# The passage from attention to the experts: route weights turned in one transpose and read back as rows, the bias product moved behind a layer, ScalarE and the route loads reordered

## The chip, the cores and the metric

One core of one Trainium2 chip. The metric is the device time of one execution in microseconds; the number compared is the median of several runs of the same kernel. TensorE, VectorE, ScalarE, GpSimd and SyncE each work through a queue of their own and wait for each other on semaphores. Only SyncE issues DMAs in this kernel.

## What is computed

The input is 16 images of 128 channels and 1024 pixels. A normalization over the channels, a linear-attention block and a residual come first; then a second normalization per pixel and a dense mixture of 8 experts, each of three layers, whose outputs are summed with weights that depend on the pixel alone and are the same for all images:

```python
x = x + conv_attention(_ln_c(x))            # per image, softmax over the pixels of k
t = _to_tokens(x)                           # (16, 1024 pixels, 128)
n = _ln_t(t)
feat = mean(n, axis=0)                      # over the 16 images
w = softmax(feat @ Wr + br, axis=-1)        # route weights: (1024 pixels, 8 experts)
h = relu(bn(einsum('bfd,edh->bfeh', n, W1) + b1))
h = relu(bn(einsum('bfeh,ehk->bfek', h, W2) + b2))
y = einsum('bfeh,ehd->bfed', h, Wo) + bo
t = t + einsum('bfed,fe->bfd', y, w)
```

The sum over the experts of `bo` (with a part of the second layer's shift folded in) times the route weights is the same for all images. The kernel computes it once, as the "bias product", and adds it to each image.

## The kernel before, in words

**Two phases.** The first loops over the 16 images (lines up to 600): attention, residual, second normalization, and the sum of the normalized images into `feat`. The second loops over 128 slots, one for each pair of image and expert: slot s is image s // 8 and expert s % 8. Between them lies a hand-written passage, in which the last image is finished, the route weights are made, and the first slots already run.

**A slot.** All tiles are 128 partitions by 1024 pixels. Weights and activations are split into a high and a low part, and each layer is a block of six matmuls of 512 columns (high by high, low by high, high by low, for two halves; `layer`, L594). For slot s:

- L1(s): layer 1 on TensorE, into the banks z1[s % 2]; `h1_high(s)` on ScalarE (L853): relu and high part; `h1_low(s)` on VectorE (L1081): low part.
- L2(s): layer 2 into z2; `weigh(s)` on VectorE (L1102): shift, relu and route weight of the expert, into the ring h2w of four tiles; `h2_high(s)` on ScalarE (L872); `h2_low(s)` on GpSimd (L1278).
- L3(s): layer 3, added up over the eight experts of an image in the banks y, for which the profile writes psum like for all banks.

In the steady loop TensorE's order in slot s is L1(s), L2(s-1), L3(s-4). L2(s-1) waits until weigh(s-2) has emptied z2.

**The banks.** `p_tok` and z2 are the same two banks, `p_chan` and y too, `p_k` is z1[0], `p_late` is z1[1].

**The passage, before.** The logits of the route weights are 8 narrow products with `wr_sb` (L702), then a softmax in small steps on VectorE and ScalarE, which ends in `route` (L1155), pixels on the partitions, [128, chunk, expert]. TensorE then, in this order:

1. turns `route` with 8 transposes (each gives 8 experts by 128 pixels) into y; ScalarE copies this to `routeT` (8 x 1024, L913);
2. makes three "spreads" for experts 0, 1, 2: 8 transposes each, of one column of `route` broadcast over 128, which give the weight of each pixel on all partitions. They go into p_late, p_k and p_tok. Spread 2 waits until z2_out(3) (L858) has moved z2 away;
3. bias product: `bo_full` by `routeT`, two matmuls into y that the trace shows as four (L717);
4. L2(4), which waits until `keep_spread(2)` (L865) has copied spread 2 out of z2's banks to `route_all`; L1(5), L3(4) (which waits until the bias product has been copied out of y, L918), L1(6), L3(5), L2(5), L3(6), and from there the slots, which start with L1(7), L2(6).

ScalarE: move_rows (L827), z2_out(3), the copy to `routeT`, h2_high(0), keep_spread(2), keep_spread(0), bias copy, h2_high(1), keep_spread(1), h1_high(5), h2_high(2), h2_high(3), then the slots with h1_high(6), h2_high(4), and so on. VectorE: h1_low(4), weigh(0), weigh(1) (both read the weights from the spreads in PSUM), weigh(2), weigh(4), h1_low(5), weigh(3), then h1_low(6), weigh(5). GpSimd: xs_lo, h2_low(0) to h2_low(3), then h2_low(4). weigh(2) and weigh(3) read both operands from SBUF; later ones read z2 in PSUM.

SyncE stores `routeT` to memory (L347), waits, and loads the rows of experts 3 to 7 in that order, each broadcast to 128 partitions (512 KB, L350); behind these stand the loads of the next image.

A wait counts what was done: L2(6) wants six weighings done, which is the one of expert 5 in VectorE's order; L3(s) wants the low parts up to s - 4.

Of the kernel before, what the change touches and what calls it, by code (L numbers as in the profile page):

```python
# [32 lines left out]
CHUNKS = PIXELS // 128  # L33
HEADS, HEAD_DIM = 8, 32
LATENT = HEADS * HEAD_DIM
EXPERTS, HIDDEN = 8, 128
# [18 lines left out]
def at(t, n):  # L55

    return isinstance(t, int) and t == n

def metaformer_kernel(nc, x, w_qkv, w_out, b_out, Wr, br, W1, W2, Wo, small, bo, ident_in, heads_in, out):  # L60
# [16 lines left out]
    SPREAD = 3  # L77
# [8 lines left out]
    with ExitStack() as ctx:  # L86
        def sb(name, shape, dt=F32):
            return ctx.enter_context(nc.sbuf_tensor(name, shape, dt))

        def sem(name):  # L90
            return ctx.enter_context(nc.semaphore(name))
# [138 lines left out]
        grown = sb("grown", [128, CHUNKS, EXPERTS])  # L230
        total = sb("total", [128, CHUNKS])
        share = sb("share", [128, CHUNKS])
        route = sb("route", [128, CHUNKS, EXPERTS])
        routeT = sb("routeT", [EXPERTS, PIXELS])
        bias_out = x1T[:].rearrange("p n c -> p (n c)")
        sb("spacer_experts", [128, 72])
        xs_in = [sb(f"xs_in{p}", [C, PIXELS]) for p in range(2)]
# [18 lines left out]
        out_stored = [sem(f"out_stored{p}") for p in range(2)]  # L256
        turned, feat_moved, logits_done, step_done = sem("turned"), sem("feat_moved"), sem("logits_done"), sem("step_done")
        grown_done, route_done, routeT_done, routeT_moved = sem("grown_done"), sem("route_done"), sem("routeT_done"), sem("routeT_moved")
        spread, spread_moved = sem("spread"), [sem(f"spread_moved{e}") for e in range(SPREAD)]
        bias_done, bias_moved, feat_most_moved = sem("bias_done"), sem("bias_moved"), sem("feat_most_moved")  # L260
        l1_done, l2_done, l3_done = sem("l1_done"), sem("l2_done"), sem("l3_done")
# [19 lines left out]
        def exists(s):  # L281
            return not isinstance(s, int) or 0 <= s < SLOTS
# [4 lines left out]
        def _(sp):  # L287
# [56 lines left out]
                    sp.dma_start(x1_dram[IMAGES - 1], x_res[1][:]).then_inc(x1_stored[1], 16)  # L344

            sp.wait_ge(routeT_moved, 1)
            sp.dma_start(route_dram, routeT[:]).then_inc(route_stored, 16)  # L347
            sp.wait_ge(route_stored, 16)
            for e in range(SPREAD, EXPERTS):
                sp.dma_start(route_all[:, e, :], route_dram[e:e + 1, :].to_broadcast([128, PIXELS])).then_inc(route_loaded[e], 16)  # L350
            for p in range(2):
                sp.wait_ge(x1_stored[p], 16 * (IMAGES // 2))
# [27 lines left out]
        def _(pe):  # L380
# [158 lines left out]
            def turn(dst, chunk):  # L539

                return turn_part(dst, 128, chunk)

            def turn_part(dst, rows, chunk, first=0, last=CHUNKS):
                for n in range(first, last):
                    mm = pe.transpose(dst[0:rows, 128 * n:128 * (n + 1)], chunk(n), ident[:])  # L545
                return mm
# [157 lines left out]
            turn_rows(IMAGES - 1)  # L704
            layer2(3, 3)
            pe.wait_ge(route_done, 1)
            turn_part(p_chan, EXPERTS, lambda n: route[:, n, :]).then_inc(routeT_done, 1)

            pe.wait_ge(rows_moved, IMAGES)
            turn(p_late, lambda n: route[:, n, 0:1].to_broadcast([128, 128])).then_inc(spread, 1)  # L710
            pe.wait_ge(h1_lo_done, 5)
            turn(p_k, lambda n: route[:, n, 1:2].to_broadcast([128, 128])).then_inc(spread, 1)
            pe.wait_ge(z2_moved, EARLY)
            turn(p_tok, lambda n: route[:, n, 2:3].to_broadcast([128, 128])).then_inc(spread, 1)
            pe.wait_ge(routeT_moved, 1)
            for n in range(2):
                mm = pe.matmul(y[:, BANK * n:BANK * (n + 1)], bo_full[:], routeT[:, BANK * n:BANK * (n + 1)], start=True, stop=True)  # L717
            mm.then_inc(bias_done, 1)
            pe.wait_ge(spread_moved[2], 1)
            layer2(4, 4)  # L720
            pe.wait_ge(spread_moved[0], 1)
            layer1_into(p_late, 5)
            layer3(4, 4, 0)
# [17 lines left out]
        def _(act):  # L741
# [113 lines left out]
            def z2_out(s):  # L855

                act.wait_ge(l2_done, s + 1)
                nc.scalar.copy(z2_early[s], z2).then_inc(z2_moved, 1)  # L858
# [49 lines left out]
            act.wait_ge(step_done, 3)  # L908
            nc.scalar.activation(grown[:].rearrange("p n e -> p (n e)"), shifted[:].rearrange("p n e -> p (n e)"), ACT.Exp).then_inc(grown_done, 1)
            move_rows(IMAGES - 1, 1)  # L910
            z2_out(3)
            act.wait_ge(routeT_done, 1)
            nc.scalar.copy(routeT[:], y[0:EXPERTS, :]).then_inc(routeT_moved, 1)  # L913
            h2_high(0, 0)
            keep_spread(2, p_tok)
            keep_spread(0, p_late)
            act.wait_ge(bias_done, 1)
            nc.scalar.copy(bias_out, y).then_inc(bias_moved, 1)  # L918
            h2_high(1, 1)
            keep_spread(1, p_k)  # L920
            h1_high(5, 5)
            h2_high(2, 2)
            h2_high(3, 3)

            def slot(s, k, image):
                if exists(s):
                    h1_high(s, k)
                if exists(s - 2):
                    h2_high(s - 2, k - 2)
                if k % EXPERTS == 4 and exists(s + EXPERTS):  # L930

                    p = 1 - k // EXPERTS
                    act.wait_ge(xs_made, image + 2)
                    wait(act, l1_done, s - 4)
                    nc.scalar.copy(xs_hi[p][:], xs_in[p][:]).then_inc(xs_hi_done, 1)
# [4 lines left out]
        def _(dve):  # L940
# [177 lines left out]
            for j in range(2):  # L1118
# [33 lines left out]
            dve.wait_ge(step_done, 4)  # L1152
            nc.vector.reciprocal(share[:], total[:]).then_inc(step_done, 1)
            dve.wait_ge(step_done, 5)
            nc.vector.tensor_tensor(route[:], grown[:], share[:].unsqueeze(2).to_broadcast([128, CHUNKS, EXPERTS]),  # L1155
                                    ALU.mult).then_inc(route_done, 1)

            h1_low(4, 4)
# [237 lines left out]
```

## Time and profile before

| what | value |
|---|---|
| runs (median) | 792.53 us (790.49, 792.53, 793.59) |
| profiled execution, its time | 792.24 us |
| its span | 790.4 us |
| TensorE busy | 775.7 us, 98% |
| GpSimd busy | 650.9 us, 82% |
| VectorE busy | 527.0 us, 67% |
| ScalarE busy | 435.6 us, 55% |
| mean granted clock of TensorE | 0.998 of full |

The span is the time that the profiler sees on the core, from the first instruction to the last; 1.8 us of the execution lie outside it. All times of rows are microseconds from the start of the span, in that one execution.
### The profile page before, as it was taken

How to read it: one execution, taken by the hardware profiler on the slowest of the kernel's cores; microseconds unless marked ns; L12 is line 12 of the kernel's file. 1: busy time of each engine (PE TensorE's matmuls, PEld its weight loads, DVE VectorE, ACT ScalarE, POOL GpSimd, SP SyncE). 2: the span in 40 equal slices, each digit the busy share in tenths (PEclk: the TensorE clock that was granted, in tenths of full speed). 3: DMA queues.
4: the chain of work that ended last, by engine and by line, in shares of the span. 5: the costliest groups of instructions: out<-in, count | busy, mean ns of one | idle time of the engine just before them, and what ended most of it. 6: DMA issues, size and time to landing. Idle time of an engine off the chain costs nothing.

```text
span 790.4 us, 12762 instructions
## 1 busy us (share of the span) xinstructions
PE 775.7 (98%) x4242; PEld 648.6 (82%) x4242; DVE 527.0 (67%) x980; ACT 435.6 (55%) x570; POOL 650.9 (82%) x518
## 2 busy tenths in 40 slices
PE   8999999999998989999999999999999999999998
PEld 6998889889886778888888888888888888888886
DVE  5688787878787656666566665666656666566665
ACT  3576767676765655455454554545545455454543
POOL 5669888888888578888888888888888888888874
PEclk9999999999999999999999999999999999999999
DMA  8124233242531423031130311303113031130100
GB/s 249 54 81 142 101 124 117 99 142 80 214 120 44 158 110 134 0 134 67 67 133 0 133 60 73 133 0 133 62 71 133 0 133 59 74 133 1 54 27 27
DMA packets 22767, 72.58 MB, mean 92 GB/s; under 512 B 2880, under 2 KB 7624, under 8 KB 20688
## 3 DMA queue, kind: packets, MB, share of 16 engines
q1 hardware_dynamic: 22736, 72.19, 25.5%
q8 instruction: 17, 0.28, 0.2%
q14 instruction: 14, 0.11, 0.0%
HBM read 55.24 MB, written 16.94 MB: 91 GB/s over the span
## 4 chain that ended last, share of the span: by engine, by line
PE 67%; DVE 1%; POOL 1%; ACT 1%; issue 1%; POOLq 0%; DVEq 0%; ACTq 0%
PE psum L594 64%; PE psum L545 1%; PE psum L584 0%; PE psum L602 0%; POOLq L86 0%; POOL h_lo L1278 0%; ACT h_hi L853 0%; PE psum L702 0%; PE psum L717 0%; POOL xn2T L1248 0%; POOL ln L1240 0%; DVE st L1039 0%; DVE ln L1056 0%; PE psum L573 0%; DVE x_res L1127 0%
## 5 line engine op out<-in xcount | busy, mean ns | idle before, releaser
L1081 DVE SCALAR_TENSOR_TENSOR h_lo<-psum,h_hi 128x1024 fp32r<-128x1024 f32 x128 | 156.8, 1225 | 191.1 <-ACT h_hi L853 191.1
L853 ACT ACTIVATE h_hi<-psum 128x1024 fp32r<-128x1024 f32 x128 | 131.6, 1028 | 236.0 <-PE psum L594 236.0
L1278 POOL TENSOR_TENSOR h_lo<-w_raw,h_hi 128x1024 fp32r<-128x1024 f32 x64 | 154.1, 2409 | 41.8 <-ACT h_hi L872 41.8
L594 PE MATMUL psum<-h_hi,w_hi 128*128 128x512 f32 x382 | 118.5, 391 | 2.3 <-DVE w_raw L1102 2.3
L1102 DVE SCALAR_TENSOR_TENSOR w_raw<-psum,minus_t,route_all 128x1024 f32<-128x1024 f32 x93 | 118.6, 1275 | 1.7 <-DMA route_all<-route_scratch 1.1
L594 PE MATMUL psum<-h_lo,w_hi 128*128 128x512 f32 x382 | 119.4, 394 | 0.0
L594 PE MATMUL psum<-h_hi,w_lo 128*128 128x512 f32 x382 | 118.4, 391 | 0.0
L1278 POOL TENSOR_TENSOR xn_lo<-feat_most,xn_hi 128x1024 fp32r<-128x1024 f32 x31 | 74.7, 2409 | 36.0 <-ACT xn_hi L872 36.0
L594 PEld LDWEIGHTS psum<-h_hi,w_hi 128*128 128x128 f32 x382 | 71.4, 188 | 19.7 <-issue 2.7
L594 PEld LDWEIGHTS psum<-h_lo,w_hi 128*128 128x128 f32 x382 | 71.9, 188 | 15.6
L1240 POOL TENSOR_TENSOR ln<-ln,const 128x8 f32<-128x8 f32 x32 | 52.6, 1643 | 38.5 <-DVE ln L1065 38.5
L594 PEld LDWEIGHTS psum<-h_hi,w_lo 128*128 128x128 f32 x382 | 71.8, 188 | 15.2
L594 PE MATMUL psum<-xs_lo,w_hi 128*128 128x512 f32 x252 | 78.5, 393 | 0.0
L594 PE MATMUL psum<-xs_hi,w_hi 128*128 128x512 f32 x252 | 78.1, 391 | 0.0
L594 PE MATMUL psum<-xs_hi,w_lo 128*128 128x512 f32 x252 | 78.1, 391 | 0.0
L1278 POOL TENSOR_TENSOR xn_lo<-w_raw,xn_hi 128x1024 fp32r<-128x1024 f32 x32 | 77.0, 2405 | 0.9 <-ACT xn_hi L872 0.9
L872 ACT CAST h_hi<-w_raw 128x1024 fp32r<-128x1024 f32 x64 | 66.7, 1042 | 2.2 <-DVE w_raw L1102 2.2
L584 PE MATMUL psum<-route_all 128*128 128x128 f32 x512 | 65.7, 276 | 0.0
L584 PEld LDWEIGHTS psum<-route_all 128*128 128x128 f32 x512 | 62.8, 191 | 1.3
L845 ACT ACTIVATE route_all<-psum,negmax 128x1024 f32<-128x1024 f32 x32 | 35.7, 1116 | 36.8 <-DVE negmax L1074 36.0
L594 PEld LDWEIGHTS psum<-xs_hi,w_hi 128*128 128x128 f32 x252 | 47.1, 188 | 10.7
L594 PEld LDWEIGHTS psum<-xs_lo,w_hi 128*128 128x128 f32 x252 | 47.3, 188 | 10.2
(192 smaller groups left out, 1489.7 us busy)
## 6 DMA issues: line engine op xcount, KB each, us to landing
rows<-rows_scratch SPq DMA_DIRECT2D x16, 1024.0 KB, 7.3
x_res<-in_x SPq DMA_DIRECT2D x16, 512.0 KB, 3.4
x_scratch<-x_res SPq DMA_DIRECT2D x16, 512.0 KB, 2.8
xs_in<-x_scratch SPq DMA_DIRECT2D x16, 512.0 KB, 5.2
x_res<-x_scratch SPq DMA_DIRECT2D x16, 512.0 KB, 3.3
route_all<-in_x SPq DMA_DIRECT2D x15, 512.0 KB, 3.8
out<-x_res SPq DMA_DIRECT2D x15, 512.0 KB, 2.6
route_all<-route_scratch SPq DMA_DIRECT2D x5, 512.0 KB, 6.3
```

Of the source, the lines that this page charges most:

```text
L545: mm = pe.transpose(dst[0:rows, 128 * n:128 * (n + 1)], chunk(n), ident[:])
L584: mm = pe.matmul(p_g[:, 128 * j:128 * (j + 1)], xnT[p][:, chunk, :], ekT[j][:, chunk, :], start=chunk == 0, stop=chunk == CHUNKS - 1)
L594: mm = pe.matmul(dst[:, px], w[:, which, e, :], part[:, px], start=first and w is w_hi and part is hi, stop=last and part is lo, skip_grou ...
L845: nc.scalar.activation(ek[j], k_out[j], ACT.Exp, bias=negmax[:, j:j + 1], accum_out=sums[p][:, j:j + 1]).then_inc(exp_done, 1)
L853: nc.scalar.activation(h1_hi[r][:], z1[r] if src is None else src, ACT.Relu).then_inc(h1_hi_done, 1)
L872: nc.scalar.copy(h2_hi[r][:], h2w[r]).then_inc(h2_hi_done, 1)
L1081: nc.vector.scalar_tensor_tensor(out=h1_lo[r][:], in0=z1[r] if src is None else src, scalar=0.0, in1=h1_hi[r][:].bitcast(F32), op0=ALU.max ...
L1102: nc.vector.scalar_tensor_tensor(out=h2w[k % RING], in0=z, scalar=minus_t2[:, e:e + 1], in1=weights, op0=ALU.max, op1=ALU.mult).then_inc(h ...
L1240: nc.gpsimd.tensor_tensor(o[:, RSTD], o[:, VARIANCE], const[:, MINUS_HALF], ALU.pow).then_inc(rstd_done[k], 1)
L1278: nc.gpsimd.tensor_tensor(h2_lo[r][:], h2w[r], h2_hi[r][:].bitcast(F32), ALU.subtract).then_inc(h2_lo_done, 1)
```

## The change

- `route` is laid out [128, expert, chunk], so its 64 columns are in the order of the rows wanted. One transpose turns all of it to 64 rows (expert and chunk) by 128 pixels. ScalarE copies these 64 x 128 to `route_rows` (in the tile `heads`, free by then). VectorE's last step of the softmax writes `route` with a stride.
- SyncE stores the 64 rows to the same memory, waits, and reads the memory back as `routeT` (8 x 1024), with a new semaphore `routeT_loaded`. The broadcasts follow, expert 4 ahead of 3.
- TensorE: the bias product stands behind L2(4) and waits for `routeT_loaded`; it no longer waits for ScalarE's copy.
- ScalarE's new order: move_rows, the copy to `route_rows`, z2_out(3), keep_spread(2), h2_high(0), keep_spread(0), h2_high(1), keep_spread(1), bias copy, h1_high(5), h2_high(2), h1_high(6), h2_high(3), then the slots without h1_high(6).

```diff
-        route = sb("route", [128, CHUNKS, EXPERTS])
+        route = sb("route", [128, EXPERTS, CHUNKS])
         routeT = sb("routeT", [EXPERTS, PIXELS])
+        route_rows = heads[0:EXPERTS * CHUNKS, :]
...
             sp.wait_ge(routeT_moved, 1)
-            sp.dma_start(route_dram, routeT[:]).then_inc(route_stored, 16)
+            sp.dma_start(route_dram.rearrange("e (n p) -> (e n) p", p=128), route_rows).then_inc(route_stored, 16)
             sp.wait_ge(route_stored, 16)
-            for e in range(SPREAD, EXPERTS):
+            sp.dma_start(routeT[:], route_dram).then_inc(routeT_loaded, 16)
+            for e in (4, 3, 5, 6, 7):
...
             pe.wait_ge(route_done, 1)
-            turn_part(p_chan, EXPERTS, lambda n: route[:, n, :]).then_inc(routeT_done, 1)
+            pe.transpose(p_chan[0:EXPERTS * CHUNKS, 0:128], route[:].rearrange("p e n -> p (e n)"), ident[:]).then_inc(routeT_done, 1)
 
             pe.wait_ge(rows_moved, IMAGES)
-            turn(p_late, lambda n: route[:, n, 0:1].to_broadcast([128, 128])).then_inc(spread, 1)
+            turn(p_late, lambda n: route[:, 0, n:n + 1].to_broadcast([128, 128])).then_inc(spread, 1)
...
-            pe.wait_ge(routeT_moved, 1)
+            pe.wait_ge(spread_moved[2], 1)
+            layer2(4, 4)
+            pe.wait_ge(routeT_loaded, 16)
             for n in range(2):
                 mm = pe.matmul(y[:, BANK * n:BANK * (n + 1)], bo_full[:], routeT[:, BANK * n:BANK * (n + 1)], start=True, stop=True)
             mm.then_inc(bias_done, 1)
-            pe.wait_ge(spread_moved[2], 1)
-            layer2(4, 4)
             pe.wait_ge(spread_moved[0], 1)
...
             move_rows(IMAGES - 1, 1)
+            act.wait_ge(routeT_done, 1)
+            nc.scalar.copy(route_rows, p_chan[0:EXPERTS * CHUNKS, 0:128]).then_inc(routeT_moved, 1)
             z2_out(3)
-            act.wait_ge(routeT_done, 1)
-            nc.scalar.copy(routeT[:], y[0:EXPERTS, :]).then_inc(routeT_moved, 1)
+            keep_spread(2, p_tok)
             h2_high(0, 0)
-            keep_spread(2, p_tok)
             keep_spread(0, p_late)
+            h2_high(1, 1)
+            keep_spread(1, p_k)
             act.wait_ge(bias_done, 1)
             nc.scalar.copy(bias_out, y).then_inc(bias_moved, 1)
-            h2_high(1, 1)
-            keep_spread(1, p_k)
             h1_high(5, 5)
             h2_high(2, 2)
+            h1_high(6, 6)
             h2_high(3, 3)
 
             def slot(s, k, image):
-                if exists(s):
+                if exists(s) and not at(s, BRIDGED):
                     h1_high(s, k)
...
-            nc.vector.tensor_tensor(route[:], grown[:], share[:].unsqueeze(2).to_broadcast([128, CHUNKS, EXPERTS]),
+            nc.vector.tensor_tensor(route[:].rearrange("p e n -> p n e"), grown[:], share[:].unsqueeze(2).to_broadcast([128, CHUNKS, EXPERTS]),
                                     ALU.mult).then_inc(route_done, 1)
```

## Rows read from the trace of the kernel before

**Rows 1.** The page, part 1: TensorE's busy time (share of the span), instructions.
```profile
PE 775.7 (98%) x4242; PEld 648.6 (82%) x4242; DVE 527.0 (67%) x980; ACT 435.6 (55%) x570; POOL 650.9 (82%) x518
```

**Rows 2.** Busy by stretch: PE, PEld, DVE, ACT, POOL, then PEclk, DMA share, GB/s.
```profile
261.00:264.30 3.30, 3.30 (x15) 2.05 (x14) 1.78 (x4) 1.85 (x4) 2.35 (x1) 0.50 0.01 3
279.80:282.10 2.30, 0.05 (x1) 0.02 (x1) 2.30 (x3) 1.67 (x3) 2.30 (x2) 1.00 0.83 351
350.00:450.00 100.00, 100.00 (x439) 82.05 (x438) 62.49 (x53) 50.56 (x52) 86.54 (x37) 1.00 0.22 79
```

**Rows 3.** Timeline of TensorE: start, us, engine, line, operation, count [idle before <-releaser].
```profile
258.11 1.92 PE L702 MATMUL psum<-wr_sb,xT 128*128 128x8 f32 x16 [0.46 <-DVE xT L1139]
...
261.91 4.84 PE L545 MATMUL psum<-ident,route 128*8 128x128 f32 x32
266.67 1.98 PE L717 MATMUL psum<-routeT,bo_full 8*128 8x512 f32 x4
268.58 0.73 PE L594 MATMUL psum<-h_hi,w_hi 128*128 128x512 f32 x2
...
270.08 0.62 PE L594 MATMUL psum<-xs_hi,w_hi 128*128 128x512 f32 x2
...
282.11 0.70 PE L594 MATMUL psum<-h_hi,w_hi 128*128 128x512 f32 x2 [2.26 <-DVE w_raw L1102]
```

**Rows 4.** Timeline of TensorE, two short windows within the transposes (lower clock, full clock).
```profile
262.08 1.91 PE L545 MATMUL psum<-ident,route 128*8 128x128 f32 x8
...
264.51 1.69 PE L545 MATMUL psum<-ident,route 128*128 128x128 f32 x14
```

**Rows 5.** Timeline of ScalarE in the passage.
```profile
267.38 1.93 ACT L865 COPY route_all<-psum 128x1024 f32<-128x1024 f32 x2
...
271.95 1.06 ACT L853 ACTIVATE h_hi<-psum 128x1024 fp32r<-128x1024 f32 x1
272.86 1.08 ACT L872 CAST xn_hi<-w_raw 128x1024 fp32r<-128x1024 f32 x1
277.54 1.05 ACT L872 CAST xn_hi<-feat_most 128x1024 fp32r<-128x1024 f32 x1 [3.60 <-DVE feat_most L1102]
278.49 1.02 ACT L853 ACTIVATE h_hi<-psum 128x1024 fp32r<-128x1024 f32 x1
```

**Rows 6.** Timeline of VectorE in the passage.
```profile
268.49 2.52 DVE L1102 SCALAR_TENSOR_TENSOR w_raw<-feat,minus_t,route_all 128x1024 f32<-128x1024 f32 x1 [0.90 <-ACT route_all L865]
272.08 1.28 DVE L1102 SCALAR_TENSOR_TENSOR w_raw<-psum,minus_t,route_all 128x1024 f32<-128x1024 f32 x1 [1.07 <-DMA route_all<-route_scratch]
...
274.41 3.10 DVE L1102 SCALAR_TENSOR_TENSOR feat_most<-xn2T,minus_t,route_all 128x1024 f32<-128x1024 f32 x1
279.55 1.23 DVE L1081 SCALAR_TENSOR_TENSOR h_lo<-psum,h_hi 128x1024 fp32r<-128x1024 f32 x1 [2.04 <-ACT h_hi L853]
280.69 1.28 DVE L1102 SCALAR_TENSOR_TENSOR w_raw<-psum,minus_t,route_all 128x1024 f32<-128x1024 f32 x1
```

**Rows 7.** Timeline of GpSimd in the passage: h2_low(0) and h2_low(2).
```profile
267.55 2.38 POOL L1278 TENSOR_TENSOR h_lo<-w_raw,h_hi 128x1024 fp32r<-128x1024 f32 x1 [3.27 <-ACT h_hi L872]
...
274.02 2.41 POOL L1278 TENSOR_TENSOR xn_lo<-w_raw,xn_hi 128x1024 fp32r<-128x1024 f32 x1 [0.36 <-ACT xn_hi L872]
```

**Rows 8.** Timeline of SyncE's DMA queue: the route store and the five loads.
```profile
264.84 0.28 SPq L347 DMA_DIRECT2D route_scratch<-routeT  x1
266.62 2.53 SPq L350 DMA_DIRECT2D route_all<-route_scratch  x5
```

**Rows 9.** Tile route_all, 262 to 300 us: landing of those five loads.
```profile
DMA to landing us min/median/max: 3.9/6.3/8.1
```

**Rows 10.** DMA issues, 0 to 20 us: KB each, median us to landing.
```profile
ident<-in_ident SPq DMA_DIRECT2D x1, 64.0 KB, 1.8
```

**Rows 11.** Tile rows_out: ScalarE's copies (ns min/median/max), landing of their stores.
```profile
L827 ACT ACTIVATE rows_out<-psum,row_bias x16: 343/354/359, 64.6 to 261.0; 16x128 f32<-16x128 f32 x16
...
DMA to landing us min/median/max: 1.3/1.4/4.9
```

More of the change, by code:

```diff
@@ L258, in metaformer_kernel @@
         grown_done, route_done, routeT_done, routeT_moved = sem("grown_done"), sem("route_done"), sem("routeT_done"), sem("routeT_moved")
+        routeT_loaded = sem("routeT_loaded")
         spread, spread_moved = sem("spread"), [sem(f"spread_moved{e}") for e in range(SPREAD)]
@@ L706, in _ @@
             pe.wait_ge(route_done, 1)
-            turn_part(p_chan, EXPERTS, lambda n: route[:, n, :]).then_inc(routeT_done, 1)
+            pe.transpose(p_chan[0:EXPERTS * CHUNKS, 0:128], route[:].rearrange("p e n -> p (e n)"), ident[:]).then_inc(routeT_done, 1)
             pe.wait_ge(rows_moved, IMAGES)
-            turn(p_late, lambda n: route[:, n, 0:1].to_broadcast([128, 128])).then_inc(spread, 1)
+            turn(p_late, lambda n: route[:, 0, n:n + 1].to_broadcast([128, 128])).then_inc(spread, 1)
             pe.wait_ge(h1_lo_done, 5)
-            turn(p_k, lambda n: route[:, n, 1:2].to_broadcast([128, 128])).then_inc(spread, 1)
+            turn(p_k, lambda n: route[:, 1, n:n + 1].to_broadcast([128, 128])).then_inc(spread, 1)
             pe.wait_ge(z2_moved, EARLY)
-            turn(p_tok, lambda n: route[:, n, 2:3].to_broadcast([128, 128])).then_inc(spread, 1)
-            pe.wait_ge(routeT_moved, 1)
+            turn(p_tok, lambda n: route[:, 2, n:n + 1].to_broadcast([128, 128])).then_inc(spread, 1)
+            pe.wait_ge(spread_moved[2], 1)
+            layer2(4, 4)
+            pe.wait_ge(routeT_loaded, 16)
             for n in range(2):
```

## Prediction

> **What bounds the kernel now.** I read the page's busy shares first. TensorE is busy 98% of the span [rows 1]. The table by stretches says where the rest is: in the long loop, 350 to 450 us, TensorE is busy 100.00 of 100 us, so nothing outside the passage can give time back or hide a loss there [rows 2]. The passage between attention and the expert loop, 258 to 283 us, is different. Two things in it cost time. From 261.0 to 264.3 us the granted clock is 0.50, the lower level of 1.2 GHz; and from 279.8 to 282.1 us TensorE is busy for 0.05 of 2.3 us [rows 2]. I then read the passage engine by engine, in order of time.
>
> On TensorE [rows 3]: 32 route transposes from 261.91, the bias product from 266.67, layer 2 of expert 4 from 268.58 and seven more blocks of six matmuls. Then the wait: 2.26 us until 282.11, for VectorE's weighting. That block is layer 2 of expert 6, which needs the weighting of expert 5.
>
> Why is that weighting late? Backwards: weigh(5) starts at 280.69 behind h1_low(6) at 279.55, which waited 2.04 us for ScalarE's h1_high(6) [rows 6]. h1_high(6) ran at 278.49, right behind h2_high(3), which waited 3.60 us for weigh(3) [rows 5]. Layer 1 of expert 6 was long done: it is the fourth of the blocks that begin at 268.58, so over by 274.3. So h1_high(6) stood in a queue behind something that it does not need. And weigh(3) itself took 3.10 us, ending at 277.51, because GpSimd's h2_low(2) ran from 274.02 to 276.43 [rows 7]: it ended 1.08 us after GpSimd did. weigh(2) shows the same: 2.52 us, ending at 271.01, which is 1.08 us after h2_low(0) ended at 269.93 [rows 6, 7]. Both read two SBUF operands; weigh(5), with one operand in PSUM, took 1.28 us beside a GpSimd instruction [rows 6].
>
> The Trainium skill, "SBUF — State Buffer", section "SBUF: two separate sides", has it that such a VectorE instruction and a GpSimd one share a port pair as an exclusive lock, and whichever starts first keeps it for its whole instruction. The two rows agree.
>
> **The change, part by part.** Times below are on the clock of the profiled run.
>
> *One transpose for eight.* Seven of the 32 transposes go. The pitch is (1.91-0.42)/7 = 0.213 us at the lower clock and (1.69-0.27)/13 = 0.109 at full [rows 4]. Nothing before 261.91 changes, so I take the lower clock to last to 264.3 again [rows 2]. The one transpose starts at 261.91, the 24 transposes of the spreads at 262.12; 10.2 of them fit before 264.3, the other 13.8 take 1.50 us: issued by 265.80, the third spread complete near 266.0. The 32 of before, by the same sum, are issued by 266.57 (bias product at 266.67 [rows 3]), so 0.77 us are saved and not 7 x 0.213. A weight load of 64 columns instead of 8 I cost at nothing within the pitch; its bound is one more pitch, 0.21. VectorE's strided write of `route` has 64 elements as before; I cost it at nothing, and 0.2 us at most.
>
> *The copy moved ahead of z2_out(3).* ScalarE now waits for the transpose first, then copies 64x128. Nearest row: a 16x128 copy from PSUM, 0.35 us [rows 11]; upper bound 1.0, the pace of a 128x1024 copy [rows 5]. It runs from 262.31 to 262.66. Queued behind it is z2_out(3), done near 263.7 (264.3 by the bound); the third spread, which needs it, starts at 265.0. Hidden either way.
>
> *Store and read back.* SyncE stores at 262.7 instead of 264.84. Before, 1.78 us passed from that issue to the next one behind its landing [rows 8]; 16-row stores landed in 1.3 to 4.9 us, median 1.4 [rows 11]. I take 1.8: the read is issued at 264.5. No row shows a read of 8 rows of 4 KB. Its ends are 1.8 us (64 KB into an empty queue) and 3.9 (the soonest of the 512 KB broadcasts) [rows 9, 10]; I take 1.8, since the queue is empty: landed at 266.3, at the latest 268.4. The broadcasts are issued from 264.9 instead of 266.62, expert 4 first: landed by 3.9 us, 268.8. Its weighting waited for that landing until 272.08 before [rows 6]; the transfer is no longer what it waits for. The loads for the next images, behind the broadcasts in SyncE's queue, move up with them.
>
> *Bias product behind layer 2 of expert 4.* This uncovers a wait. Layer 2 of expert 4 writes the banks of spread 2, so it waits for keep_spread(2); the bias product used to fill that time. keep_spread(2) is now ScalarE's next instruction and waits for the third spread: 266.05 to 267.05. TensorE starts layer 2 at about 267.2, the hand-over taking 0.1 to 0.2 us as before (the first copy of the pair at 267.38 ends near 268.4, TensorE starts at 268.58) [rows 3, 5]. So TensorE issues nothing from 265.8 to 267.2, 1.4 us (1.1 in the profile, which lets the last transpose end at 266.1). Then: layer 2, first block after a wait, 270.08-268.58 = 1.50; bias 268.58-266.67, without its hand-over 1.85 [rows 3]: layer 1 of expert 5 starts at 270.55, ends at 272.0. Behind that new wait in TensorE's queue stands all the rest, and it costs nothing as long as the read lands before 268.7.
>
> *ScalarE's order.* Behind keep_spread(2), with a pace of 0.93 us [rows 5]: h2_high(0) 267.0, keep_spread(0) 267.95, h2_high(1) 268.9, keep_spread(1) 269.8, bias copy 270.75 (bias done 270.68) to 271.78. Layer 3 of expert 4 needs the bias copy: 271.98, just when TensorE comes to it. h2_high(0) is 0.6 us later than before, so GpSimd's h2_low(0) starts near 268.3 instead of 267.55 and ends at 270.7; layer 3 needs it at 272.0. weigh(2), started at 267.2 with GpSimd idle, no longer meets the lock. h1_high(5) starts at 272.08 (271.95 before).
>
> *h1_high(6) ahead of h2_high(3).* This takes the 2.04 us wait away. The chain: h1_high(5) at 272.08; h2_high(2) 0.91 later for 1.08 [rows 5], GpSimd's h2_low(2) 0.08 behind that (as 274.02 behind 273.94), at 274.15, for 2.41 [rows 5, 7]. On VectorE h1_low(5) starts at 273.17 and weigh(3) 1.14 later (as 279.55 to 280.69 [rows 6]), at 274.31: 0.16 us too late for the port, so it ends 1.08 behind GpSimd, at 277.64. h1_high(6) is done by then, so h1_low(6) starts at 277.56, weigh(5) 1.14 later at 278.70 for 1.28, and layer 2 of expert 6 is free 0.14 later, at 280.12 [rows 3, 6].
>
> *Who is last now.* TensorE: from 272.0 six blocks (layer 3 of expert 4, layer 1 of 6, layer 3 of 5, layer 2 of 5, layer 3 of 6, layer 1 of 7). A block is 6 x 100/439 = 1.37 us [rows 2]; 272.0 + 8.24 = 280.24. So TensorE itself is last, 0.12 us behind the chain, and the wait disappears. Layer 2 of expert 6 starts at 280.24 instead of 282.11: 1.87 us, plus 0.08 for a first pair of 0.62 instead of 0.70 [rows 3]. Sum: **1.9 us saved**. h2_low(3) then runs 278.8 to 281.2, needed at 281.65; later blocks come each 4.1 us per expert as before, so the gain stays to the end.
>
> The profiled run took 792.24 us (span 790.4, and 1.8 outside it), 0.3 under the median of 792.53; 792.24 - 1.9 = 790.3, and on the median **790.6 us**, or 0.24% less.
>
> **The rivals.**
>
> *The port falls the other way* (0.10). weigh(3) misses the port by 0.16 us. If it gets it, it ends near 275.5, h2_low(2) slips to 275.5 to 277.9 and layer 3 of expert 6 starts 0.5 us late: 791.1. For it: the small distance. Against: both hang on the same h1_high(5), so the order is fixed, and GpSimd won by 0.39 before. By the Trainium skill's lock rule, named above, the later one is blocked wholly; it decides for neither.
>
> *A second drop of the clock* (0.13). The one drop came right after 1.9 us of narrow logits products behind a wait [rows 3]. The new idle time, 1.1 to 1.4 us right behind transposes, could bring another: 3.3 us at half speed [rows 2] put TensorE, now the bound, back by 1.65: 792.3. Against: the 2.26 us wait at 279.8 left the clock at 1.00 [rows 2]. The Trainium skill, "TensorE: Matmul & The Clock Gate", section "HAM oscillation — how this bites in real kernels", warns of bursts with idle between; the row at 279.8 shows a single gap passing without.
>
> *The read back comes late, slower than before* (0.06). Place: TensorE at 268.7, before the bias product. Each microsecond past it is lost whole, since all behind it is TensorE's own queue; beyond 270.6 the gain is gone. With the slowest store, 4.9 us, the read is issued at 267.65, and with 3.9 lands at 271.55: 2.9 us late, 793.5. For it: two round trips stand before TensorE where there was none. Against: the median of those sixteen stores is 1.4 us [rows 11], and the queues are empty here.
>
> *It does not do what it says* (0.09): some other queue keeps layer 2 of expert 6 at 282.1, or h2_low(3) takes the gain back at once: 792.5.
>
> **How the numbers follow.** Forecast 0.62, at 790.6, with 0.1 to 0.5 us either way from the bounds. The three times before lie 3.1 us apart, so a median can come out 1.5 from its centre: 788.9 at the low end. At the high end the second drop and no gain (792.3 to 792.5) are taken in: 792.9. The late read is left out. A measurement here tells about 0.5%, 4 us, from no change. 1.9 us is under that; a gain of 4 would need both losses of the passage gone, 0.03; a loss of 4 a read 6 us late, 0.03; within 0.5%, 0.94.
>
> **What would show it.** Right: 25 route transposes instead of 32; TensorE idle of about 1.1 us ahead of layer 2 of expert 4; no wait of VectorE for h1_high(6); no 2.26 us wait before layer 2 of expert 6; weigh(2) near 1.2 us, weigh(3) still near 3.3. Wrong: a wait of TensorE for the read, a second stretch at clock 0.50, or a wait before layer 2 of expert 6 that is left and ends on weigh(5).

## The result, and the profile after

The changed kernel takes 789.16 us (median of 10; 788.60 to 790.52) where the kernel before, run beside it, takes 792.23 us: a ratio of 0.9962, 95% interval 0.9952 to 0.9972, or 3.1 us less. Forecast were 1.9 us less, 790.6 us. The profiled execution took 788.60 us, span 786.8. Fourteen executions, nine of them of the kernel before, took 800 to 804 us at a clock like the others'; the ratios count most of them, and the comparisons by clock below leave them out.

The stretches first (busy time of PE, PEld, DVE, ACT, POOL, then the clock, DMA share and GB/s); they answer rows 2:

```profile
261.00:264.30 3.30, 3.05 (x25) 2.65 (x25) 3.04 (x4) 1.26 (x3) 2.36 (x1) 1.00 0.05 12
...
279.80:282.10 2.30, 2.30 (x12) 1.89 (x11) 2.30 (x2) 0.86 (x1) 2.30 (x2) 1.00 0.03 11
```

Both losses of [rows 2] are gone in this execution: TensorE is busy 2.30 of 2.30 us where it stood still, and, which was not forecast, the granted clock is 1.00 from 261.0 to 264.3.

TensorE in the passage (start, us, engine, line, operation, count, idle time before), the answer to [rows 3]. Line numbers moved by a few; L705 is the logits product that was L702:

```profile
257.29 1.92 PE L705 MATMUL psum<-wr_sb,xT 128*128 128x8 f32 x16 [0.46 <-DVE xT L1143]
...
261.13 0.30 PE L710 MATMUL psum<-ident,route 128*64 128x128 f32 x1 [0.41 <-DVE route L1159]
261.26 2.91 PE L548 MATMUL psum<-ident,route 128*128 128x128 f32 x24
265.27 0.74 PE L597 MATMUL psum<-h_hi,w_hi 128*128 128x512 f32 x2 [1.10 <-ACT route_all L868]
...
266.86 1.98 PE L722 MATMUL psum<-routeT,bo_full 8*128 8x512 f32 x4
268.77 0.72 PE L597 MATMUL psum<-xs_hi,w_hi 128*128 128x512 f32 x2
...
278.50 0.65 PE L597 MATMUL psum<-h_hi,w_hi 128*128 128x512 f32 x2
```

The passage comes 0.82 us sooner here (logits at 257.29, before 258.11 [rows 3]). That was lost or won in the attention phase, in which the two programs do not differ. So steps are best counted from the logits. From there to layer 2 of expert 6, the block that stood waiting, it was 282.11 - 258.11 = 24.00 us and is 278.50 - 257.29 = 21.21. These 2.79 us hold the order and the clock together; the runs below part them. Behind that block both executions take the same 508.3 us to the end.

ScalarE ([rows 5]): the small copy, keep_spread(2), h1_high(5), h1_high(6) at 273.20, and h2_high(3) behind it:

```profile
261.46 0.26 ACT L915 COPY heads<-psum 64x128 f32<-64x128 f32 x1 [0.94 <-PE psum L710]
...
264.21 1.01 ACT L868 COPY route_all<-psum 128x1024 f32<-128x1024 f32 x1 [1.57 <-PE psum L548]
...
270.46 1.02 ACT L856 ACTIVATE h_hi<-psum 128x1024 fp32r<-128x1024 f32 x1 [0.56 <-PE psum L597]
...
273.20 1.03 ACT L856 ACTIVATE h_hi<-psum 128x1024 fp32r<-128x1024 f32 x1 [0.79 <-PE psum L597]
276.01 1.05 ACT L875 CAST xn_hi<-feat_most 128x1024 fp32r<-128x1024 f32 x1 [1.78 <-DVE feat_most L1106]
```

VectorE ([rows 6]): weigh(2), weigh(4), weigh(3), h1_low(6), weigh(5):

```profile
265.32 1.28 DVE L1106 SCALAR_TENSOR_TENSOR w_raw<-feat,minus_t,route_all 128x1024 f32<-128x1024 f32 x1 [0.43 <-ACT route_all L868]
268.96 1.28 DVE L1106 SCALAR_TENSOR_TENSOR w_raw<-psum,minus_t,route_all 128x1024 f32<-128x1024 f32 x1 [2.35 <-POOL h_lo L1282]
...
272.66 3.32 DVE L1106 SCALAR_TENSOR_TENSOR feat_most<-xn2T,minus_t,route_all 128x1024 f32<-128x1024 f32 x1
275.90 1.21 DVE L1085 SCALAR_TENSOR_TENSOR h_lo<-psum,h_hi 128x1024 fp32r<-128x1024 f32 x1
277.04 1.27 DVE L1106 SCALAR_TENSOR_TENSOR w_raw<-psum,minus_t,route_all 128x1024 f32<-128x1024 f32 x1
```

h1_low(6) follows weigh(3) at once; the 2.04 us wait for ScalarE is gone. weigh(2), which now starts ahead of h2_low(0), takes 1.28 us instead of 2.52. weigh(3) still meets GpSimd. GpSimd ([rows 7]), where the first row holds h2_low(0), 2.58 us long, and h2_low(1), and the second is h2_low(2):

```profile
266.25 4.95 POOL L1282 TENSOR_TENSOR h_lo<-w_raw,h_hi 128x1024 fp32r<-128x1024 f32 x2 [2.74 <-ACT h_hi L875]
272.50 2.40 POOL L1282 TENSOR_TENSOR xn_lo<-w_raw,xn_hi 128x1024 fp32r<-128x1024 f32 x1 [1.30 <-ACT xn_hi L875]
```

h2_low(2) starts at 272.50, weigh(3) 0.16 us later at 272.66, and it ends 1.08 us after GpSimd does, as before. SyncE ([rows 8]): the store, the read back, the broadcasts:

```profile
261.75 0.52 SPq L349 DMA_DIRECT2D route_scratch<-heads  x1
263.59 0.28 SPq L351 DMA_DIRECT2D routeT<-route_scratch  x1
263.92 2.45 SPq L353 DMA_DIRECT2D route_all<-route_scratch  x5
```

### The profile page after: what moved, and what is told of

It reads as the page before. It is cut to its first block, busy times and chain, and to the rows that moved or that the text cites. A ratio compares the mean times of both kernels' runs of the same rounds, so it can differ in the third digit from the quotient of the medians.

```text
span 786.8 us, 12749 instructions
## 1 busy us (share of the span) xinstructions
PE 772.1 (98%) x4235; PEld 645.6 (82%) x4235; DVE 525.7 (67%) x980; ACT 434.8 (55%) x570; POOL 650.6 (83%) x518
## 4 chain that ended last, share of the span: by engine, by line
PE 68%; DVE 3%; ACT 1%; issue 1%; POOL 1%; POOLq 0%; DVEq 0%; ACTq 0%
PE psum L597 65%; PE psum L548 1%; PE psum L587 0%; PE psum L605 0%; DVE st L1043 0%; DVE ln L1060 0%; POOLq L86 0%; DVE rawmax L1075 0%; POOL h_lo L1282 0%; DVE ln L1064 0%; PE psum L576 0%; PE psum L705 0%; PE psum L722 0%; POOL ln L1244 0%; DVE x_res L1131 0%
```

## The experiments

Each kernel ran beside the kernel before on the same chip. Every comparison depends on one thing. Beside its time, each execution has a mean granted clock, and the executions of one kernel fall into classes by it. One stretch of 3.3 us at clock 0.50 lowers the mean by 0.002. I count an execution with 0.999 or 1.000 as one without such a drop (the last 0.001 can come from the end of the span), one with 0.997 or 0.998 as having one drop, wherever it lies, one with 0.995 or 0.996 as having two. The table gives the number of executions and their median in us. The kernels ran on several chips: the 19 executions of before without a drop have medians of 790.6 to 791.2 on three of them, so half a microsecond between two rows of the table, with a handful of executions each, is not much.

| kernel | no drop | one | two | all |
|---|---|---|---|---|
| before, all with a clock on record (90) | 19: 790.84 | 64: 792.15 | 7: 793.76 | 791.98 |
| changed, both times (15) | 12: 789.00 | 3: 789.97 | | 789.09 |
| only_h1 | 5: 788.95 | 6: 789.39 | | 789.25 |
| h1_back, both times | 3: 791.02 | 16: 792.46 | 1: 794.87 | 792.39 |
| bias_first | 2: 789.32 | 2: 790.11 | 7: 792.39 | 791.98 |
| eight_turns | 6: 790.35 | 6: 791.13 | | 790.73 |
| pool_yields | 5: 789.62 | 5: 791.05 | | 790.76 |
| spread2_early | 8: 788.33 | 2: 788.94 | 2: 790.55 | 788.58 |
| filler | 3: 791.27 | 6: 792.07 | 2: 793.96 | 792.02 |
| spread2_filler | 4: 788.48 | 1: 789.24 | | 788.62 |

Theory 1 going in was that the order on ScalarE is the whole mechanism, worth about 2 us, and that the surplus over it is the clock. The rivals: that the shorter turn or the moved bias product carry the gain, and that the clock has nothing to do with it.

### before_again: the kernel before, unchanged

> The kernel before, unchanged, to see the granted clock of each of its executions. The changed kernel saved 3.1 us where 1.9 were forecast, and its profiled execution has no stretch at 0.50 after 261 us, where the one of before has. Theory 1 (the surplus is the clock): most executions of before show a mean clock of 0.998, against 3 of 10 of the changed kernel; median 792.2. Theory 2 (the surplus is the shorter passage itself): the mean clock of before is 1.000 about as often as that of the changed kernel, and the median is 792.2 all the same.

792.35 us, ratio 0.9998 (0.9975 to 1.0020). Of its 11 executions 2 had no drop, 7 one and 2 two. So the drop of [rows 2] is the normal case for before, and the changed kernel mostly goes without: theory 1 of the clock.

### only_h1: before, with h1_high(6) alone moved

```diff
             h2_high(2, 2)
+            h1_high(6, 6)
             h2_high(3, 3)
 
             def slot(s, k, image):
-                if exists(s):
+                if exists(s) and not at(s, BRIDGED):
                     h1_high(s, k)
```

> Before, with h1_high(6) alone moved ahead of h2_high(3). Theory 1 (that order is the whole of the mechanism): layer 2 of expert 6 is free about 280.1 instead of 282.1, 2.0 us saved, 790.2, and the clock as in before. Rival (the parts need each other, since other waits of the old passage end as late): under 0.8 us saved, 791.5 or more.

789.25 us, ratio 0.9954 (0.9932 to 0.9977): one moved instruction gives all that the whole change gives. Without a drop it is 788.95 against the changed kernel's 789.00, and 1.9 us under before. ScalarE, h1_high(6) and h2_high(3):

```profile
273.98 1.03 ACT L853 ACTIVATE h_hi<-psum 128x1024 fp32r<-128x1024 f32 x1 [0.46 <-PE psum L594]
277.13 1.05 ACT L872 CAST xn_hi<-feat_most 128x1024 fp32r<-128x1024 f32 x1 [2.12 <-DVE feat_most L1103]
```

TensorE, logits, layer 2 of expert 4, the last pair before layer 2 of expert 6, and that layer; then weigh(5) on VectorE:

```profile
258.87 1.92 PE L702 MATMUL psum<-wr_sb,xT 128*128 128x8 f32 x16 [0.46 <-DVE xT L1140]
...
268.16 0.74 PE L594 MATMUL psum<-h_hi,w_hi 128*128 128x512 f32 x2
...
278.82 0.62 PE L594 MATMUL psum<-xs_lo,w_hi 128*128 128x512 f32 x2
279.57 0.71 PE L594 MATMUL psum<-h_hi,w_hi 128*128 128x512 f32 x2
```

```profile
278.15 1.27 DVE L1103 SCALAR_TENSOR_TENSOR w_raw<-psum,minus_t,route_all 128x1024 f32<-128x1024 f32 x1
```

h1_high(6) stands 3.2 us ahead of h2_high(3). Layer 2 of expert 6 comes 20.70 us after the logits, half a microsecond sooner than in the changed kernel's profile, and no wait is listed for it. About 0.3 us of one is left all the same: pairs come every 0.46 us elsewhere, this one 0.75 us after the one before it and 0.15 behind the end of weigh(5). So the other moves together cost the passage some 0.5 us at full clock, which the medians do not resolve. The expected 790.2 was for the clock of before, but the six executions with a drop lie under it too, at 789.39, and no run shows why.

### h1_back and h1_back_again: the changed kernel without that move

```diff
-            h1_high(6, 6)
             h2_high(3, 3)
...
-                if exists(s) and not at(s, BRIDGED):
+                if exists(s):
                     h1_high(s, k)
```

> The changed kernel, with h1_high(6) put back behind h2_high(3). Theory 1: the chain h2_high(3), h1_high(6), h1_low(6), weigh(5) ends 2.1 us later again, 791.2. Rival (the shorter turn and the moved bias product carry the gain): within 0.5 us of the changed kernel, 789.2 to 789.7.

> The changed kernel with h1_high(6) put back, again; the program is the same as the changed kernel's up to 270 us, so the drop near 261 us has the same causes in both. Theory 1: the share of executions without the drop is about that of the changed kernel beside it, or differs without a reason in the passage; at equal clock it is 2.0 to 2.3 us slower than the changed kernel. Theory 2: again all of them with the drop, 792.4.

792.43 us, ratio 0.9993 (0.9963 to 1.0023), and the second time 792.91, ratio 1.0009 (0.9975 to 1.0042): all of the gain is gone, 2.0 us within the class without a drop (three executions) and 2.5 with one. It is more than the first expectation, 791.2, which had the clock of the changed kernel. Of the second expectation's theories the first fits at equal clock; three of its nine counted executions have no drop, which is neither none, as the second had it, nor the share of the changed kernel beside it, all five. VectorE, h1_low(6) and weigh(5):

```profile
279.67 1.23 DVE L1084 SCALAR_TENSOR_TENSOR h_lo<-psum,h_hi 128x1024 fp32r<-128x1024 f32 x1 [2.04 <-ACT h_hi L856]
280.81 1.27 DVE L1105 SCALAR_TENSOR_TENSOR w_raw<-psum,minus_t,route_all 128x1024 f32<-128x1024 f32 x1
```

The 2.04 us wait for ScalarE is back to the hundredth. TensorE in the same profile, which had a drop from 260.5 to 263.9:

```profile
258.00 1.92 PE L705 MATMUL psum<-wr_sb,xT 128*128 128x8 f32 x16 [0.46 <-DVE xT L1142]
...
266.90 0.74 PE L597 MATMUL psum<-h_hi,w_hi 128*128 128x512 f32 x2 [1.10 <-ACT route_all L868]
...
270.40 0.73 PE L597 MATMUL psum<-xs_hi,w_hi 128*128 128x512 f32 x2
...
282.23 0.70 PE L597 MATMUL psum<-h_hi,w_hi 128*128 128x512 f32 x2 [1.93 <-DVE w_raw L1105]
```

Layer 2 of expert 4 stands 8.90 us behind the logits, layer 1 of expert 5 12.40, and layer 2 of expert 6 24.23, with its wait for weigh(5). So the rest of the change, with the order undone, is worth nothing: 791.02 against 790.84 for before without a drop.

The second profile told more. It had no drop near 261; it had one later. Logits and layer 2 of expert 6 on TensorE:

```profile
259.65 1.92 PE L705 MATMUL psum<-wr_sb,xT 128*128 128x8 f32 x16 [0.46 <-DVE xT L1142]
...
282.93 0.70 PE L597 MATMUL psum<-h_hi,w_hi 128*128 128x512 f32 x2 [1.91 <-DVE w_raw L1105]
```

With no drop between them that is 23.28 us, and 21.21 in the changed kernel's profile: at full clock the order alone is worth 2.07 us. TensorE in two stretches, the wait before layer 2 of expert 6 and what follows it:

```profile
280.90:282.90 2.00, 0.12 (x1) 0.00 (x0) 2.00 (x3) 1.37 (x3) 2.00 (x2) 1.00 0.24 98
283.70:287.00 3.30, 3.30 (x9) 2.59 (x8) 1.50 (x2) 0.17 (x1) 3.30 (x3) 0.50 0.00 0
```

The same in `filler`, whose passage is that of before:

```profile
278.00:280.30 2.30, 0.08 (x1) 0.02 (x1) 2.30 (x3) 1.67 (x3) 2.30 (x2) 1.00 0.76 319
281.20:284.50 3.30, 3.30 (x10) 2.53 (x9) 1.38 (x2) 0.05 (x1) 3.30 (x3) 0.50 0.00 0
```

In both, TensorE stands still for about 2 us and then the clock falls for 3.3 us, less than 1 us behind the wait. In the profile of before the same wait left the clock at 1.00 [rows 2], but that execution had had its drop already, at 261, and so had the first profile of h1_back. So the wait that the change removes probably had a second price: it is a second place where the clock can fall.

### after_again: the changed kernel, unchanged, beside these

> The changed kernel, unchanged, beside the next three on one chip. Of the first comparison 7 of 10 executions of it had a mean clock of 1.000 (median 789.05) and 3 of 0.998 (789.97); of 75 executions of before only 5 had 1.000 (790.6), most 0.998 (792.2). Theory 1 (the surplus over the forecast is the drop of the clock, which comes or not by where the passage falls on the clock's own time, not by the change): the share of executions at 1.000 is different from 7 in 10 here, and within one clock level the times are as then: 789.0 at 1.000, 790.0 at 0.998. Theory 2 (the change itself keeps the clock up): again about 7 in 10 at 1.000, median 789.2.

788.96 us, ratio 0.9963 (0.9950 to 0.9976), with all 5 executions at 1.000. With the first ten, 12 of 15 have no drop, where 71 of 90 of before have one or two. The share is that of theory 2, the changed kernel itself keeping the clock up. But h1_back, the same program up to 270 us, has 3 of 20, so the change cannot act at 261 through what TensorE does there; it can at the second place, behind the wait. The counts fit that: of the kernels with the 2 us wait (before, h1_back, filler) 96 of 121 executions have a drop, of those without it (changed, only_h1, eight_turns, pool_yields, spread2_early, spread2_filler) 25 of 65. For the first place the profiles speak for theory 1. Leaving out the two with filling, there are twelve: the seven with a drop near 261 have their logits at 257.50 to 258.31 us, the five without at 257.29 or at 258.52 and later. Where the passage falls in the execution goes with that drop; twelve profiles do not show that it causes it.

### bias_first: the bias product ahead of layer 2 of expert 4 again

```diff
-            pe.wait_ge(spread_moved[2], 1)
-            layer2(4, 4)
             pe.wait_ge(routeT_loaded, 16)
             for n in range(2):
...
             mm.then_inc(bias_done, 1)
+            pe.wait_ge(spread_moved[2], 1)
+            layer2(4, 4)
```

> The changed kernel, with the bias product ahead of layer 2 of expert 4 again (it still waits for the read back). Theory 1 (the move only exchanges one idle time for another): the product starts when the read lands, near 265.4, hides keep_spread(2), and layer 1 of expert 5 starts within 0.3 us of 268.77: 789.0 to 789.6. Rival (the move is worth the product's 1.9 us): 790.5 to 791.

792.18 us, ratio 0.9980 (0.9946 to 1.0014): neither range. Without a drop the two executions give 789.32, as theory 1 had it. But 7 of 11 have two drops. TensorE, the bias product and layer 2 of expert 4, and then two stretches with their clock, one at the start of the span and one behind the product:

```profile
267.70 1.98 PE L720 MATMUL psum<-routeT,bo_full 8*128 8x512 f32 x4 [1.32 <-DMA routeT<-route_scratch]
269.61 0.95 PE L597 MATMUL psum<-h_hi,w_hi 128*128 128x512 f32 x2
```

```profile
10.60:13.90 3.30, 3.30 (x11) 2.27 (x10) 2.64 (x11) 1.01 (x1) 3.14 (x7) 0.50 1.14 301
270.00:273.30 3.30, 3.30 (x9) 2.57 (x8) 0.99 (x1) 2.06 (x3) 3.30 (x2) 0.50 1.02 326
```

The product waits 1.32 us for the read back, issued 1.9 us earlier. Then the clock falls at 270.0, and the nine matmuls of that stretch, of two blocks, run at half speed. The other drop of this execution lies near 11 us, far ahead of the passage, so not all of the drops are the order's. By the two executions without a drop the exchange of one idle time for the other is about free at equal clock. That the order "idle, narrow product, block" instead of "idle, block, product" brings drops is not shown: spread2_early, with the second order, has a drop at the same place in its profile.

### eight_turns: eight transposes, the large copy, no read back

```diff
-            sp.dma_start(route_dram.rearrange("e (n p) -> (e n) p", p=128), route_rows).then_inc(route_stored, 16)
+            sp.dma_start(route_dram, routeT[:]).then_inc(route_stored, 16)
             sp.wait_ge(route_stored, 16)
-            sp.dma_start(routeT[:], route_dram).then_inc(routeT_loaded, 16)
...
-            pe.transpose(p_chan[0:EXPERTS * CHUNKS, 0:128], ...).then_inc(routeT_done, 1)
+            turn_part(p_chan, EXPERTS, lambda n: route[:, :, n]).then_inc(routeT_done, 1)
...
-            pe.wait_ge(routeT_loaded, 16)
+            pe.wait_ge(routeT_moved, 1)
...
-            nc.scalar.copy(route_rows, p_chan[0:EXPERTS * CHUNKS, 0:128]).then_inc(routeT_moved, 1)
+            nc.scalar.copy(routeT[:], y[0:EXPERTS, :]).then_inc(routeT_moved, 1)
```

> The changed kernel, with eight transposes into y, the 8x1024 copy and no read back, as before; the orders of the change stay. Theory 1 (the turn is worth its own length): seven transposes of 0.109 us at full clock put the spreads 0.76 us later, and the 1.0 us copy ahead of z2_out(3) another 0.3: 0.8 to 1.1 us lost, 790.0 to 790.3, more where the clock drops. Rival (hidden, because the third spread or ScalarE sets the start of layer 2 of expert 4 anyway): within 0.3 us, 789.2 to 789.5.

790.73 us, ratio 0.9971 (0.9942 to 1.0000); 1.35 us more than the changed kernel without a drop, 1.2 with one, where 0.8 to 1.1 were expected. Spread 2 and layer 2 of expert 4 on TensorE:

```profile
266.11 1.09 PE L547 MATMUL psum<-ident,route 128*128 128x128 f32 x8 [0.25 <-ACT xn2T L860]
268.30 0.73 PE L596 MATMUL psum<-h_hi,w_hi 128*128 128x512 f32 x2 [1.10 <-ACT route_all L867]
```

Spread 2 now waits for z2_out(3) behind the 1.00 us copy, as expected. So the new order needs the single turn and its small copy, though by h1_back nothing in them is gained over before. The run undoes turn, copy and read back together; it does not price one of them.

### read_last: the read back behind the five broadcasts

```diff
-            sp.dma_start(routeT[:], route_dram).then_inc(routeT_loaded, 16)
             for e in (4, 3, 5, 6, 7):
                 ...
+            sp.dma_start(routeT[:], route_dram).then_inc(routeT_loaded, 16)
```

> The changed kernel, with the read back issued behind the five broadcasts instead of ahead of them: the rival of the late read, made to happen. If the queue works in order, the read lands behind the last broadcast, near 273 to 274 on the clock of the changed kernel's profile, 6 to 7 us after the bias product could start: 795 to 796. If small reads pass between the broadcasts, it lands within 2 us of its issue, near 268.2: 1.3 us lost, 790.5.

800.29 us, ratio 1.012 (1.0039 to 1.0202), with a mean clock of 0.991 to 0.993. The bias product and the next block on TensorE, and the stretch with its clock:

```profile
273.82 3.78 PE L722 MATMUL psum<-routeT,bo_full 8*128 8x512 f32 x4 [5.53 <-DMA routeT<-route_scratch]
277.53 1.22 PE L597 MATMUL psum<-xs_hi,w_hi 128*128 128x512 f32 x2
```

```profile
270.80:281.00 10.20, 7.18 (x12) 3.96 (x13) 0.79 (x1) 1.52 (x2) 1.68 (x1) 0.50 0.85 342
```

The queue works in order: the read of 32 KB, issued at 266.35, lands near 273.8, and TensorE waits 5.53 us. The 6 us are as forecast; the time is 4 to 5 us above the 795 to 796 expected. The clock accounts for it: it is 0.50 for 10.2 us from within that wait on, and in that stretch TensorE does 7.18 us of work at half speed, which by an estimate from these two figures costs 3.6 us. This execution also has the drop near 261, for the rest.

### pool_yields: h2_low(2) held until weigh(3) is done

```diff
+            pool.wait_ge(h2w_done, 5)
             h2_low(2, 2)
```

> The changed kernel, with h2_low(2) on GpSimd held until weigh(3) is done: the rival of the port falling the other way, made to happen. If the two share one port: weigh(3) takes about 1.2 us instead of 3.32, h2_low(2) starts at 273.9 instead of 272.5, and layer 3 of expert 6 starts 0.6 us late, which is not caught up: 789.8. If weigh(3) is slow for another reason (its SBUF operands, the DMA traffic), it still takes over 2.5 us, and the time grows by 2 us or more.

790.76 us, ratio 0.9965 (0.9933 to 0.9996), above the expected 789.8, since half of the executions have a drop; 0.6 us more than the changed kernel without a drop, as expected, and 1.1 more with one. weigh(3) and h1_low(6) on VectorE, layer 3 and layer 2 of expert 6 on TensorE:

```profile
274.31 1.27 DVE L1106 SCALAR_TENSOR_TENSOR feat_most<-xn2T,minus_t,route_all 128x1024 f32<-128x1024 f32 x1
275.92 1.23 DVE L1085 SCALAR_TENSOR_TENSOR h_lo<-psum,h_hi 128x1024 fp32r<-128x1024 f32 x1 [0.33 <-ACT h_hi L856]
```

```profile
278.13 0.74 PE L597 MATMUL psum<-xn_hi,w_hi 128*128 128x512 f32 x2 [0.56 <-POOL xn_lo L1282]
...
281.01 0.62 PE L597 MATMUL psum<-h_hi,w_hi 128*128 128x512 f32 x2
```

weigh(3) takes 1.27 us instead of 3.32. Meeting GpSimd's h2_low(2) is the whole of its extra length. And going first loses: TensorE waits 0.56 us for h2_low(2).

### spread2_early: the idle time filled

```diff
-            pe.wait_ge(h1_lo_done, 5)
-            turn(p_k, ...).then_inc(spread, 1)
             pe.wait_ge(z2_moved, EARLY)
             turn(p_tok, ...).then_inc(spread, 1)
+            pe.wait_ge(h1_lo_done, 5)
+            turn(p_k, ...).then_inc(spread, 1)
...
+            z2_out(3)
             act.wait_ge(routeT_done, 1)
             nc.scalar.copy(route_rows, ...).then_inc(routeT_moved, 1)
-            z2_out(3)
```

The counts of the waits on `spread` follow the new order.

> The changed kernel, with spread 2 ahead of spread 1 and z2_out(3) ahead of the small copy, so that keep_spread(2) runs beside spread 1 and TensorE does not idle 1.1 us ahead of layer 2 of expert 4. If that idle time is now the loss that is left and the chain behind it moves with it: 0.6 to 0.9 us saved, 788.3 to 788.6. If the read back or weigh(2), which may now meet the port, ends as late: within 0.2 us of the changed kernel.

788.58 us, ratio 0.9940 (0.9907 to 0.9972), the fastest of all: 0.7 us under the changed kernel without a drop. The spreads and layer 2 of expert 4:

```profile
262.42 3.06 PE L548 MATMUL psum<-ident,route 128*128 128x128 f32 x24
265.70 0.73 PE L597 MATMUL psum<-h_hi,w_hi 128*128 128x512 f32 x2 [0.23 <-ACT route_all L868]
```

The wait there is 0.23 us instead of 1.10. This version beats both kernels, by 0.6 us in the median over the changed one; the two ran on different occasions, and their ranges overlap. The profiled execution, at 790.65, is one of its two with two drops:

```profile
259.50:262.80 3.30, 3.30 (x11) 2.58 (x12) 2.45 (x7) 0.86 (x3) 1.23 (x1) 0.50 0.01 3
269.80:273.10 3.30, 3.30 (x9) 2.56 (x9) 1.61 (x3) 1.76 (x3) 2.56 (x1) 0.50 1.02 340
```

### filler and spread2_filler: two matmuls into the idle time ahead of the logits

```diff
             pe.wait_ge(h1_lo_done, 4)
+            keep_running(2)
             pe.wait_ge(feat_moved, 1)
```

> Before, with two more matmuls of 128 columns into the idle 0.5 us of TensorE ahead of the logits products; nothing waits for them. If the drop near 261 us comes from what TensorE did in the stretch with the wait and the narrow products: fewer executions with the drop, and 1.5 us less in those, median 790.6 to 791.5. If it has another cause (the phase alone): over 9 in 10 with 0.998 or less as in before, 792.2.

> The changed kernel with spread 2 ahead of spread 1, z2_out(3) ahead of the small copy, and the two filling matmuls ahead of the logits. If the filling works, the drop near 261 us is rare and the median falls to the 788.1 that the version without filling showed at clock 1.000; if not, 788.6 as without it.

792.07 us, ratio 1.0016 (0.9994 to 1.0039): 3 of 11 executions without a drop, as in before. The filling does nothing, or not enough; and since the profile shows the drop at the other place, behind the wait, a filling at one place could not have settled it. With spread2_early it gives 788.62, ratio 0.9957 (0.9944 to 0.9970), as without it; 4 of 5 executions have no drop, 8 of 12 without the filling, which decides nothing.

## Why the prediction was right, and where it was not

The measured time lies in the range, 788.9 to 792.9, though near its low end, and within 0.5%, which had 0.94. That it lies inside is in part luck: the low end was there for scatter, and what brought the time down to it was a change of the clock that the forecast did not have. Step by step, counted from the logits where it matters:

- *What bounds the kernel now*: right. only_h1 and h1_back show from both sides that h1_high(6), standing behind h2_high(3), was the loss.
- *One transpose for eight, the copy*: the copy was right, 0.26 us (0.35 taken). The 0.77 us for the turns was not measured by itself: by eight_turns, turn, copy and read back together are worth 1.2 to 1.35 us within the new order.
- *Store and read back*: right. From the store's issue to the read's it took 1.84 us (1.8 taken), and bias_first shows the read landing 1.9 us behind its issue (1.8 taken). No wait of TensorE for it.
- *The uncovered wait*: right, 1.10 us (1.1).
- *The port*: right. weigh(2) 1.28 us (near 1.2), weigh(3) 3.32 (near 3.3), missed by 0.16 us (0.16). By the Trainium skill's lock rule ("SBUF — State Buffer", section "SBUF: two separate sides") the one that starts first keeps the port for its whole instruction. The runs agree: weigh(3), second by 0.16 us, takes 3.32 us, and 1.27 in pool_yields, where GpSimd is held back; weigh(2), first, takes 1.28, and h2_low(0), which comes within it, 2.58 instead of 2.38.
- *Who is last*: right. weigh(5) ends at 278.31, and TensorE starts layer 2 of expert 6 at 278.50, one pitch of 0.46 us behind the pair before it. With the hand-over of 0.14 the chain is 0.05 us ahead (0.12 was forecast).
- *The clock*: this step failed. "Nothing before 261.91 changes, so I take the lower clock to last to 264.3 again." In 12 of 15 executions no drop comes at all. At equal clock the sum was right: 790.84 to 789.00 without a drop, 1.8 us, and 792.15 to 789.97 with one, 2.2 us, against 1.9. The remaining 1.2 us of the 3.1 come with the change of class: most executions of before pay for one drop (792.15), most of the changed kernel for none (789.00).

I had argued that the 2.26 us wait "left the clock at 1.00" and so that a gap of that kind is free. That was read from one execution, and one in which the clock had fallen 20 us earlier; filler and h1_back_again show drops that start right behind the same wait. The rival of a second drop was thereby put on the wrong side: removing a wait could also remove a drop. Only the 0.03 for "both losses of the passage gone", priced at a gain of 4 us, held that; the profiled execution lost both and saved 3.6. The Trainium skill, "TensorE: Matmul & The Clock Gate", section "HAM oscillation — how this bites in real kernels", with its warning of idle between bursts, had the better of my row: the two drops behind the wait agree with it, though the page tells of waits in every round of a loop and this is a single one.

The rival of the late read had the right place and half the price: read_last lost the 6 us of its wait and some 5 more with the clock. The rival of the port, made to happen, cost 0.6 us without a drop (0.5).

What stays open is why the changed kernel has fewer drops than only_h1 (3 of 15 against 6 of 11), which removes the same wait. With so few executions that may be chance. Nor is it settled what sets the place of the drop from one execution to the next, or why the drop near 261 goes with where the passage falls.

## What to carry to other kernels

Ask of every wait in a queue whether the instruction that waits needs what stands ahead of it: one relu that stood behind a cast waiting for something else was the whole gain at equal clock, and the other moves together brought nothing. Sort executions by their granted clock before comparing two kernels, since a median can move by the share of executions in each class; and do not take from one profile that a wait is free for the clock. When a wait is removed, ask which engine comes next and by how much: here the chain and TensorE were within 0.1 us of each other, so speeding up weigh(3) (the port) brought nothing, and filling TensorE's own idle time brought 0.7 us.

## What the runs showed of the hardware that was not expected

- A wait of TensorE of about 2 us was followed by 3.3 us at half clock in two profiled executions (filler, h1_back_again), and by none in the profiles of before, before_again and h1_back, where the clock had fallen near 261 already.
- One drop costs the kernel before 1.3 us in the median (790.84 to 792.15), of the 1.65 that 3.3 us of work at half speed would lose.
- A wait of 5.5 us (read_last) had 10.2 us at 0.50 from within it on.
- weigh(3) and GpSimd's h2_low(2), started 0.16 us apart, took 3.32 and 2.40 us; the second to start pays, and weigh(3) alone took 1.27.
- A read of 32 KB queued behind 2.5 MB of broadcasts took 7.4 us to land (read_last); in an empty queue 1.9 (bias_first).
